# The norm ahead of a router, made in two halves of 128 columns

## The diff under test

Norm 3 is made in two halves of columns like norms 1 and 2. The first half's centred values lie in `B[6]`, the second half's in `B[1]`; the variances lie in `B[2]` and `B[3]`. The residual's centring product becomes two of 128 columns, the second behind `probsT(3)` and behind the wait for `s_v1_ev` (which tells that `B[1]` has been read). The projection's four products run half by half, all behind the second copy of `ctxT`. Square, the mean product, Ln, Exp and the multiplication are each two instructions of 128 columns. The router's two blocks each wait for their own half. Of the `keep_clock` products 2 + 5 around the mean product become 1 + 4, in bank 5.

```diff
-        HCS, VS = {1: (7, 2), 2: (0, 2)}, {1: (0, 1), 2: (1, 3)}
+        HCS, VS = {1: (7, 2), 2: (0, 2), 3: (6, 1)}, {1: (0, 1), 2: (1, 3), 3: (2, 3)}
...
-            pool.wait_ge(s_x, 6)
+            pool.wait_ge(s_x, 7)
             pool.wait_ge(s_h2, 1)
             gp.tensor_tensor(resT3[:, :], hT[2][:, :], xC[3][:, :], ALU.add).then_inc(s_res3, 1)
...
                 for h, cols in enumerate(HALVES):
                     act.wait_ge(s_hc, done + h + 1)
-                    sc.activation(sq[k][:, cols], B[HCS[k][h]][:, cols], ACT.Square).then_inc(s_sq, 1)
+                    if k == 3:
+                        act.wait_ge(s_boc_ev, 1)
+                        sc.activation(sq[k][:, cols], B[HCS[k][h]][:, cols], ACT.Square, bias=bo_col[:, 1:2]).then_inc(s_sq, 1)
+                    else:
+                        sc.activation(sq[k][:, cols], B[HCS[k][h]][:, cols], ACT.Square).then_inc(s_sq, 1)
...
-            deviation(3)
+            deviation_halves(3)
...
-            dve.wait_ge(s_hc, 6)
             dve.wait_ge(s_boc_ev, 1)
-            dve.wait_ge(s_rs, 6)
-            ve.scalar_tensor_tensor(xC[3][:, :], B[6][:, 0:HALF], bo_col[:, 1:2], rs[3][:, :], ALU.add, ALU.mult).then_inc(s_x, 1)
+            for h, cols in enumerate(HALVES):
+                dve.wait_ge(s_hc, 6 + h)
+                dve.wait_ge(s_rs, 6 + h)
+                ve.scalar_tensor_tensor(xC[3][:, cols], B[HCS[3][h]][:, cols], bo_col[:, 1:2], rs[3][:, cols], ALU.add,
+                                        ALU.mult).then_inc(s_x, 1)
...
-            mm(B[6][:, 0:HALF], lhsT=centre[:, :], rhs=hT[2][:, :], start=True, stop=False, skip_group_check=True)
+            mm(B[6][:, HALVES[0]], lhsT=centre[:, :], rhs=hT[2][:, HALVES[0]], start=True, stop=False, skip_group_check=True)
             pe.wait_ge(s_et_ev_a, 2)
             probsT(3)
             pe.wait_ge(s_v1_ev, 1)
+            mm(B[1][:, HALVES[1]], lhsT=centre[:, :], rhs=hT[2][:, HALVES[1]], start=True, stop=False, skip_group_check=True)
             context(0)
             context(1)
...
-            for c in range(2):
-                pe.wait_ge(s_ctxT_ev, c + 1)
-                ins = mm(B[6][rows[c], 0:HALF], lhsT=Wo1c[:, :], rhs=ctxT[:, c * HALF:(c + 1) * HALF], start=False, stop=True,
-                         skip_group_check=True)
-            ins.then_inc(s_hc, 1)
-            keep_clock(3, 2)
-            pe.wait_ge(s_sq, 6)
-            mm(B[1][:, 0:HALF], lhsT=mean64[:, :], rhs=sq[3][:, :], start=True, stop=True).then_inc(s_var, 1)
-            keep_clock(2, 5)
+            pe.wait_ge(s_ctxT_ev, 2)
+            for h, cols in enumerate(HALVES):
+                for c in range(2):
+                    ins = mm(B[HCS[3][h]][rows[c], cols], lhsT=Wo1c[:, :], rhs=ctxT[:, c * HALF + h * P:c * HALF + (h + 1) * P],
+                             start=False, stop=True, skip_group_check=True)
+                ins.then_inc(s_hc, 1)
+            keep_clock(5, 1)
+            for h, cols in enumerate(HALVES):
+                pe.wait_ge(s_sq, h + 6)
+                mm(B[VS[3][h]][:, cols], lhsT=mean64[:, :], rhs=sq[3][:, cols], start=True, stop=True).then_inc(s_var, 1)
+            keep_clock(5, 4)
             pe.wait_ge(s_rwb, 3)
-            pe.wait_ge(s_x, 6)
             for j in range(2):
+                pe.wait_ge(s_x, 6 + j)
                 ins = mm(B[2][:, 2 * j * EXPERTS:2 * (j + 1) * EXPERTS], lhsT=xC[3][:, j * P:(j + 1) * P], rhs=rwB[:, :],
                          start=True, stop=True)
             ins.then_inc(s_lg, 1)
```

## What the kernel has to compute

```python
h = h + _L0_ffn_ref(_layernorm(h), ...)
h = h + _L1_attn_ref(_layernorm(h), ...)      # 8 heads, ends with out @ Wo + bo
h = h + _L1_ffn_ref(_layernorm(h), ...)       # top 2 of 8 experts

def _layernorm(x, axis=-1, eps=1e-05):
    m = jnp.mean(x, axis=axis, keepdims=True)
    v = jnp.var(x, axis=axis, keepdims=True)
    return (x - m) / jnp.sqrt(v + eps)

def _moe(tokens, router_w, w1, b1, w2, b2):
    logits = tokens.astype(jnp.float32) @ router_w.astype(jnp.float32).T
    probs = jax.nn.softmax(logits, axis=-1)
    rw, re = jax.lax.top_k(probs, TOP_K)
...
    out = tokens
    for e in range(E):
        h = jax.nn.gelu(tokens @ w1[e] + b1[e], approximate=False)
        y = h @ w2[e] + b2[e]
        out = out + combine[:, e:e + 1] * y
    return out
```

## The kernel as it stood

| What | Value |
|---|---|
| median of 3 runs | 71.36 us (71.33 to 71.44) |
| the profiled execution itself | 71.47 us |
| its span, first to last instruction | 69.6 us |
| granted TensorE clock, mean | 1.0 |
| PE busy | 60.6 us, 87% of the span |
| PEld busy | 39.6 us, 57% |
| DVE busy | 41.7 us, 60% |
| ACT busy | 29.7 us, 43% |
| POOL busy | 13.5 us, 19% |
| chain that ended last, by engine | PE 61%, DVE 12%, DMA 9%, ACT 7%, POOL 3% |

### Profiler output for the unedited kernel

One profiled execution on the slowest core, in us unless ns is written; L12 is line 12 of the kernel. 1 busy time (PEld: TensorE's weight loads), 2 busy tenths in 40 slices (PEclk: granted clock), 3 DMA queues, 4 the chain that ended last, 5 costly groups with the idle time before them and its releaser, 6 DMA issues.

```text
span 69.6 us, 1990 instructions
## 1 busy us (share of the span) xinstructions
PE 60.6 (87%) x830; PEld 39.6 (57%) x839; DVE 41.7 (60%) x111; ACT 29.7 (43%) x69; POOL 13.5 (19%) x32
## 2 busy tenths in 40 slices
PE   3995896999999999999989995959999969989940
PEld 1330462787698578564448565548794318654910
DVE  2491039975699995535962546999563025756830
ACT  0240012431748852177764425259604283953030
POOL 6800039200000892058304000000000004000000
PEclk9999999999999999999999999999999999999999
DMA  0799999950000000000000000000000000000003
GB/s 0 182 381 370 392 225 243 235 175 0 0 9 0 0 0 9 0 0 5 0 0 0 0 9 5 0 9 0 0 9 0 0 0 0 0 0 0 0 0 75
DMA packets 2390, 4.07 MB, mean 58 GB/s; under 512 B 780, under 2 KB 1230, under 8 KB 2382
## 3 DMA queue, kind: packets, MB, share of 16 engines
q1 hardware_dynamic: 1568, 3.49, 17.4%
q10 hardware_dynamic: 781, 0.46, 2.2%
q0 software_dynamic: 32, 0.00, 0.0%
HBM read 3.82 MB, written 0.13 MB: 57 GB/s over the span
## 4 chain that ended last, share of the span: by engine, by line
PE 61%; DVE 12%; DMA 9%; ACT 7%; POOL 3%; issue 3%; DVEq 0%; ACTq 0%; POOLq 0%
DMA Xt<-in_x_dram 9%; PE psum L717 8%; PE psum L711 6%; DVE top L533 4%; ACT ge L457 3%; POOL WoS L300 3%; PE psum L727 3%; PE psum L928 3%; PE psum L974 3%; PE psum L819 3%; PE psum L770 3%; PE psum L1066 2%; PE psum L746 2%; DVE E L632 2%; DVE top L630 2%
## 5 line engine op out<-in xcount | busy, mean ns | idle before, releaser
L717 PE MATMUL psum<-warm 128*128 128x512 bf16 x44 | 14.5, 441 | 1.7 <-DVE warm L479 1.2
L717 PEld LDWEIGHTS psum<-warm 128*128 128x128 bf16 x53 | 5.2, 109 | 6.8 <-issue 3.6
L300 POOL TENSOR_TENSOR WoS<-pack_attn,top 128x256 f32<-128x256 f32 x5 | 3.1, 647 | 10.1 <-DVE top L540 10.1
L492 DVE TENSOR_TENSOR onehot<-idb,iota 128x2048 bf16<-128x2048 bf16 x4 | 4.8, 1241 | 0.0
L335 POOL TENSOR_TENSOR resT<-hT,xC 128x256 f32<-128x256 f32 x1 | 0.7, 724 | 20.0 <-DVE xC L661 20.0
L428 ACT ACTIVATE E<-E 128x512 f32<-128x512 f32 x4 | 2.5, 631 | 3.1 <-DVE E L632 3.1
L727 PE MATMUL psum<-Xt,pack_wp 128*64 128x256 f32 x16 | 2.2, 390 | 1.1 <-DMA Xt<-in_x_dram 1.1
L457 ACT ACTIVATE ge<-psum,pack_moe 128x512 f32<-128x512 f32 x4 | 2.5, 687 | 1.2 <-PE psum L1026 1.2
L711 PE MATMUL psum<-pack_ident,E 128*128 128x128 f32 x16 | 2.5, 276 | 0.7 <-DVE E L632 0.7
L630 DVE TENSOR_REDUCE top<-psum 128x8 f32<-128x512 f32 x4 | 2.7, 683 | 0.4 <-PE psum L943 0.4
L498 DVE TENSOR_TENSOR centre<-pack_ident,mean 128x128 f32<-128x128 f32 x1 | 0.3, 293 | 4.4 <-DMA pack_ident<-in_ident_dram 4.4
(11 more groups left out here) (206 smaller groups left out, 134.6 us busy)
## 6 DMA issues: line engine op xcount, KB each, us to landing
Xt<-in_x_dram SPq DMA_DIRECT2D x1, 1024.0 KB, 6.4
Xt<-in_x_dram SPq DMA_DIRECT2D x1, 512.0 KB, 7.4
pack_both<-in_both_dram SPq DMA_DIRECT2D x2, 240.2 KB, 8.8
pack_moe<-in_moe_dram SPq DMA_DIRECT2D x1, 450.0 KB, 9.8
pack_mid<-in_mid_dram SPq DMA_DIRECT2D x1, 327.5 KB, 9.7
pack_attn<-in_attn_dram SPq DMA_DIRECT2D x1, 288.0 KB, 8.0
pack_expert<-in_expert_dram SPq DMA_DIRECT2D x2, 130.0 KB, 9.4
pack_wp<-in_wp_dram ACTq DMA_DIRECT2D x1, 192.0 KB, 5.8
```

Source lines behind the costliest of these rows:

```text
L300: gp.tensor_tensor(WoS[:, s, 4 * u:4 * u + 4, :].rearrange("p (b n) d -> p b n d", b=2), bc(WoT[:, 2 * u:2 * u + 2, :], 1, 2), bc(top0[:, ...
L492: ve.tensor_tensor(onehot[:, 16 * k:16 * k + 16, :], bc(idb[:, k, :], 1, 16), iota16[:, :, :], ALU.is_equal).then_inc(s_hot, 1)
L717: mm(B[bank][:, :], lhsT=warm[:, 0:P], rhs=warm[:, :], start=True, stop=True)
```

## On the chip

Change in run time: -0.78%.

The changed kernel takes 71.11 us (median of 7 runs, 70.86 to 74.47) against 71.47 before (7 runs, 71.33 to 71.78): ratio 0.9922, 95% interval 0.9894 to 0.9951. On the 71.36 us shown before that is 70.80; 70.79 was forecast. Counted from the start of the last exponential (52.48 us there, 48.91 here), the two profiles agree to 0.01 us at the router's load and at the last copy.

What follows compares the result with a forecast made beforehand. A chain of waits through TensorE and the norm's ladder, one engine working while others wait, bounds the kernel. Ladder gain 0.79 less 0.22 for centring gives 0.57: 71.36 to 70.79 us; range 70.52 to 71.10.

Steps and rivals of the forecast that it cites:

- The stage is on the path: Premise: the third norm's stage lies on the wait chain setting the end, so time saved there is saved at the end.
- slack of 1.22: ScalarE's Gelu table was to end at 58.14, the first Gelu to start at 59.36: 1.22 us off the path.
- The centring half: Second half of the centring product, moved directly ahead of the context products, uncovered: costs 0.22 us.
- bound (0.11, 0.42): Limits on the moved centring product's cost: 0.11 if the fourth group begins a pass sooner, 0.42 with another gap.
- Projection: Ladder step 1, projection load to Square: 0.68 to 0.49 us with output halves side by side, gain 0.19.
- Square to Exp: Ladder step 2, first Square's start to first Exp's: 1.83 to 1.47 us, gain 0.36.
- Exp to multiplication: Ladder step 3, first Exp to VectorE's multiplication: 0.42 + 0.12 before, 0.31 + 0.12 for the half, gain 0.11.
- multiplication to router: Ladder step 4, multiplication's start to router load: 0.48 + 0.12 before, 0.35 + 0.12 for the half, gain 0.13.
- The halves do not overlap: Rival: second halves start only when first ones end, or projection passes take turns; about 71.05 us, chance 0.13.
- nothing arrives: Rival: something that does not move, as Gelu table or DVE steps behind the logits, ends last; 71.36 us, chance 0.05.
- The clock: Rival: dropping two clock-keeping products lowers TensorE's clock; expert and last products take up to 2.8 more, 73.6 us, chance 0.04.
- The sum: Ladder gains 0.19 + 0.36 + 0.11 + 0.13 = 0.79, less 0.22 for the centring product: 0.57 us gained.

## Review

### Why the prediction was right

- **The stage is on the path.** Yes: 0.61 gained between the last exponential and the router's load (8.69 before, 8.08 now) arrives at the last copy as 0.61 (18.31 to 17.70). Nothing behind the router became the bound. GpSimd's addition and the Gelu table gave nothing away: the table ends at 56.61 + 1.28 = 57.89, the Gelu starts at 58.78, so 0.89 of the slack of 1.22 is left.
- **The centring half.** Forecast 0.22, measured 0.20 by the context load. That it costs at all, because its cover is gone, is shown by the two runs that move it: the whole product late costs 0.40, the half put back gives 0.18. The context load starts 0.43 behind the last transpose's start (50.47 - 50.04; 0.42 forecast). The hundredths between 0.22 and 0.20 are a small error of the prediction: it held that a shorter product ahead of the fourth group saves nothing there, but the last transpose now starts 1.13 behind the exponential (50.04 - 48.91) and not 1.16. Neither bound (0.11, 0.42) was near.
- **Projection.** Forecast gain 0.19, measured 0.20. That the output halves run side by side, which the step took from other products, is shown by the run in the old order.
- **Square to Exp.** Forecast and measured 1.47; the halves of Ln start 0.27 apart (55.57 and 55.84) and last 0.37 and 0.36, as in the earlier trace rows. Most of the 0.36 gained lies at the mean product: from Square's end to Ln it was 0.85 and is 0.58 (54.62 + 0.37 = 54.99 to 55.57). Square itself is 0.10 shorter, and Ln to Exp is 0.01 longer (0.52 for 0.51), since the first Exp stands behind the second Ln. A row of an earlier norm of the same shape was worth more here than any reckoning.
- **Exp to multiplication, multiplication to router.** Forecast 0.43 and 0.47, measured 0.43 and 0.47. The second of them was also taken away by itself: 0.25 of loss, more than the 0.13 of that row of the sum, since with two multiplications and one wait the step is longer than one whole multiplication was. The pitch of 0.21, read from an operation of another kind, is 0.26 for these multiplications; it cost nothing, for the router's four loads still take 0.52, as in the earlier trace rows.
- **The halves do not overlap; nothing arrives.** Both refuted: by the starts above, and by the last copy.
- **The clock.** In both profiles of the change it is 1.0 in this stage, and the two dropped products cost nothing. But the mechanism that was given 0.04 is real: with all twelve products gone the profile shows the fall inside the ladder, and all four executions have a lower mean clock; with only the five of the ladder gone, such executions were more frequent, at a place not shown. The bound worked out for it, up to 2.8 us, put the loss into the expert products and the last products. Of the 2.0 measured in the stage 0.48 lie in the ladder and 1.49 behind the router's load (57.67 to 68.78, for 56.99 to 66.61), and the last products ran at 1.00 again. What the change keeps, among it five such products between projection and router, was enough in these profiles.
- **The sum.** 0.57 forecast, 0.61 in the stage: 0.02 from the centring half, the rest hundredths of the ladder. By the ratio the whole gains 0.78% with an interval of 0.5 to 1.1%, which holds it.

### What to carry to other kernels

In this ladder between engines two halves gained, although two half operations together take longer than the whole one did, because each engine starts behind a shorter first half, and the second half of a step runs beside the next step's work on the first. To forecast that, add up start-to-start distances of a stage that is already halved, not durations. Then look for what the halving pushes out from under its cover; here one product in another place took a quarter of the gain, and a free bank gave it back. Products that only keep the clock are not idle ballast: here two could go without loss and twelve could not. Drop few at a time, and look at the granted clock over several executions, not at one profile.

### What the runs showed of the hardware

- Two independent halves of 128 columns on ScalarE start 0.27 apart though each lasts 0.36 to 0.37 (Square, Ln); Exp's halves start 0.20 apart, last 0.30 each and take 0.50 in all. A pair of Ln takes 0.63 where the whole took 0.47. The Trainium skill (VectorE: DVE Perf Modes, section on the TRN2 errata) has many small tiles pay a fixed cost each where operations read SBUF. Square and Ln read PSUM; of ScalarE's steps here only Exp reads SBUF, and its pair takes 0.50 where the whole took 0.42, so the cost shows, and most of it is hidden by the overlap of the halves. The gain of 0.35 that the prediction gave for halves without overlap did not come; 0.61 came.
- Once fallen, the clock stayed at its lower level for about 6.8 us (54.7 to 61.5), and the fall was paid for in the router and expert part too: 3.39 against 2.00 for the expert products alone.
- Four passes that go in pairs into the two output halves of the array take about as long as two: with two of four taken out, the wait shrank by 0.02, and eight such passes take 0.65 where eight in turn at 0.11 would take 0.88.
